# Second attention: the row tiles of the maximum pass in the opposite order

### What does this kernel compute?

```python
def _L1_attn_ref(X, W_q, W_k, W_v, W_o):
    Xr = rope(X)
    ...
    scores = jnp.einsum('bghsd,bgtd->bghst', Q, K) / jnp.sqrt(jnp.float32(D_K))
    mask = jnp.triu(jnp.ones((s, s), dtype=scores.dtype), k=1) * -1000000000.0
    attn = jax.nn.softmax(scores + mask, axis=-1)
    out = jnp.einsum('bghst,bgtd->bghsd', attn, V)
    ...
    return out @ W_o.T
...
x = x + _layernorm(_L1_attn_ref(_layernorm(x, axis=-1), ...), axis=-1)
```

### What does the change do?

In the causal (second) attention the maximum pass takes row tile t instead of NT - 1 - t: a unit with t = 0 now has 128 keys beside 512 queries, and one with t = 3 has 512 keys beside 128 queries. The non-causal first attention keeps its order. `opening`, which runs 8 units of the maximum pass alone, takes the same new order.

```diff
+            def row_tile(t):
+                return t if causal else NT - 1 - t
+
...
                 def score(b, u, j):
...
                     g, t = divmod(u, NT)
-                    h, i = g * HG + j, NT - 1 - t
+                    h, i = g * HG + j, row_tile(t)
...
                 def mask(u, j, piece):
 
                     g, t = divmod(u, NT)
-                    i = NT - 1 - t
+                    i = row_tile(t)
...
                 def maximum(b, u, j):
                     g, t = divmod(u, NT)
-                    i = NT - 1 - t
+                    i = row_tile(t)
```

### Where does the old version spend its time?

The page is one execution under the profiler, slowest core; times in us unless marked ns, Lnnn a source line. Parts: engine busy times, 40 slices in busy tenths (PEclk is TensorE's granted clock), DMA queues, the critical chain, the costliest instruction groups (busy, mean ns, idle before and its releaser), DMA issues.

```text
span 1154.8 us, 23160 instructions
## 1 busy us (share of the span) xinstructions
PE 966.6 (84%) x8129; PEld 469.8 (41%) x8129; DVE 881.9 (76%) x1977; ACT 697.0 (60%) x1415; POOL 579.6 (50%) x711
## 2 busy tenths in 40 slices
PE   1699999989899999429999865899989999998763
PEld 0123323323232332218887642445444444454442
DVE  4889989798978886337779876777777787678496
ACT  1278877677767787307777622755656556567641
POOL 1423446675848362542153755847668664311154
PEclk9899999899989998859999975988989889899886
DMA  7455362626344423216787642221121321200011
GB/s 207 102 156 162 130 193 97 200 98 184 119 157 133 143 86 126 85 59 194 249 260 229 202 140 64 69 57 56 53 59 40 86 61 29 78 3 3 1 28 46
DMA packets 86940, 128.30 MB, mean 111 GB/s; under 512 B 12324, under 2 KB 59684, under 8 KB 85796
## 3 DMA queue, kind: packets, MB, share of 16 engines
q1 hardware_dynamic: 82728, 118.42, 34.1%
q0 software_dynamic: 4096, 8.40, 2.4%
HBM read 64.13 MB, written 62.13 MB: 109 GB/s over the span
## 4 chain that ended last, share of the span: by engine, by line
PE 29%; DVE 10%; POOL 9%; issue 4%; ACT 3%; DMA 1%; SPq 0%; POOLq 0%; DVEq 0%; ACTq 0%
PE PV L484 5%; PE PS L1184 3%; PE PS L1186 3%; PE PS L1185 3%; PE PS L527 3%; DVE MX L689 3%; PE PS L497 2%; DVE stat L248 2%; PE PS L507 1%; POOL XN L277 1%; ACT arena L629 1%; PE PM L447 1%; POOL rstd L272 1%; PE PS L537 1%; PE PV L1195 1%
## 5 line engine op out<-in xcount | busy, mean ns | idle before, releaser
L689 DVE TENSOR_REDUCE MX<-PS 128x2 f32<-128x1024 f32 (+3 forms) x512 | 517.7, 1017 | 144.2 <-PE PS L537 81.7
L629 ACT ACTIVATE arena<-PS 128x512 f32<-128x512 f32 (+3 forms) x1024 | 476.6, 518 | 203.1 <-PE PS L507 110.9
L527 PE MATMUL PS<-ops 48*128 48x512 bf16 (+3 forms) x1024 | 312.0, 368 | 48.3 <-DVE MX L689 27.0
L497 PE MATMUL PS<-ops 50*128 50x512 bf16 (+3 forms) x1024 | 315.8, 362 | 32.8 <-DMA ops<-MT 16.6
L484 PE MATMUL PV<-arena,VO 128*32 128x512 f32 (+3 forms) x2048 | 252.7, 568 | 1.2 <-ACT arena L629 1.2
L527 PEld LDWEIGHTS PS<-ops 48*128 48x128 bf16 x1024 | 82.3, 96 | 278.8 <-issue 180.8
L269 POOL TENSOR_TENSOR ve<-mv,eps 128x4 f32<-128x4 f32 x56 | 15.0, 268 | 257.3 <-DVE mv L257 256.7
L497 PEld LDWEIGHTS PS<-ops 50*128 50x128 bf16 x1024 | 88.1, 94 | 114.2 <-ACT arena L629 70.2
L537 PE MATMUL PS<-W 64*128 64x64 bf16 x1024 | 109.2, 199 | 0.0
L507 PE MATMUL PS<-W 64*128 64x64 bf16 x1024 | 107.5, 196 | 0.0
L507 PEld LDWEIGHTS PS<-W 64*128 64x128 bf16 x1024 | 89.2, 100 | 18.9 <-issue 3.9
(11 more groups left out here) (176 smaller groups left out, 1605.5 us busy)
## 6 DMA issues: line engine op xcount, KB each, us to landing
WB<-expert_weights SPq DMA_DIRECT2D x46, 512.0 KB, 5.0
grouped_rows<-RT SPq DMA_DIRECT2D x80, 256.0 KB, 2.7
ops<-scratch_q SPq DMA_DIRECT2D x64, 192.0 KB, 3.8
expert_weights<-WST SPq DMA_DIRECT2D x8, 1024.0 KB, 7.0
scratch_q<-SPL SPq DMA_DIRECT2D x16, 384.0 KB, 2.6
ops<-scratch_k SPq DMA_DIRECT2D x32, 192.0 KB, 4.2
ZTK<-grouped_rows SPq DMA_DIRECT2D x23, 256.0 KB, 4.5
grouped_rows<-YOUT SPq DMA_DIRECT2D x23, 256.0 KB, 4.1
```

The lines of the kernel that those rows point to most:

```text
L497: return pe.matmul(ONE_B[j][:, q0(t):T], KO[r, b % 2, keys_at(h), t * 128:(t + 1) * 128], QO[r, b % 2, h // 2, q0(t):T], start=True, stop= ...
L527: return pe.matmul(PAIR_A[j // 2][:, at:at + keys(i)], QO[r, b % 2, h // 2, i * 128:(i + 1) * 128], KO[r, b % 2, keys_at(h), 0:keys(i)], s ...
L629: nc.scalar.activation(P[:, u % 4, 2 * half + j, q0(t):T], ONE_B[j][:, q0(t):T], ACT.Exp).then_inc(S["p_ready"], 1)
L689: nc.vector.tensor_reduce(MX[:, b % 2, g, i, :].rearrange("p (r k) -> p r k", r=2)[:, :, j // 2], PAIR_A[j // 2].rearrange("p (r s) -> p r ...
```

### What were the times without the change?

| what | value |
|---|---|
| time, median of 3 runs | 1156.0 us (1154.29 to 1157.29) |
| the profiled execution: its own time, its span | 1156.58 us, 1154.8 us |
| busy: PE, DVE, ACT, POOL | 84%, 76%, 60%, 50% |
| 850 to 1000 us, L689 maximum of two heads, 128x1024 / 128x768 / 128x512 / 128x256 | 1214 / 954 / 682 / 423 ns |
| 850 to 1000 us, L629 exponent of one head, 128x512 / 128x384 / 128x256 / 128x128 | 609 / 489 / 382 / 272 ns |
| 880 to 920 us, of 40 us: PE, DVE, ACT busy; granted clock | 35.86, 31.11, 23.76 us; 0.87 |

### Did it help?

New time over old: 1.0137, so slower.

The kernel after takes 1172.56 us (median of 4, 1162.71 to 1173.03), the kernel before 1155.14 us in the same comparison: ratio 1.0137, 95% interval 1.0106 to 1.0168, so 12 to 19 us slower. Its profiled execution took 1172.18 us with a span of 1170.4 us.

A forecast was written before the change was run, and what follows sets the result against it. The prediction took TensorE as close to setting the pace in the second attention. Wider pairs added 24 us, a little more at the lowered clock, and mismatched heavy units a few us: 1183 us, range 1160 to 1205.

The forecast's parts named there:

- a few us: Second attention: heavy exponent and heavy maximum units delay TensorE in different units, buffers reaching one unit ahead; a few us more.
- a pair costs about its wider member: Second attention, TensorE: paired scores start together, so the wider sets the time; 0.82 to 1.02 us, 24 us in all.
- price for equal pairs: TensorE's time from pair to pair: 0.13 us at 128 columns, 0.18 at 256, estimated 0.23 at 384, 0.28 at 512.
- The faster case: Second attention: waits for maxima vanish, wider pairs hide behind ScalarE, time falls to about 1130 us; chance of faster 0.15.

### Why the prediction had the direction and not the reason

**What was measured.** The kernel is 1.4% slower (1172.56 us after 1155.14 us), nearly all of it in the second attention. In the two traces that attention took 384.5 us from its first unit with exponents to its last instead of 372.1, 12.4 us more, at the same granted clock (0.905 and 0.904). The forecast was 1183 us, slower, with most of the loss from one term. That term turned out to be nothing, and the one that was put at "a few us" carried the loss; that the time still fell into the range of 1160 to 1205 us was luck.

**The term that failed: "a pair costs about its wider member", 24 us.** The prediction took from equal pairs that two scores start together, and concluded that a narrow score beside a wide one saves nothing, so that four unit kinds cost 1.02 us instead of 0.82 for each pair. Its price for equal pairs was right: from one pair of 512 columns to the next the trace before shows the 0.28 us that it had estimated. But equal pairs can't tell "the wider member" from "each half of the array's rows has its own stream", and the second is what happens. In each half unit the first head's two scores, for the maxima and for the exponents, go to one half of the rows, the second head's two to the other half, in opposite order. After the change each half of the rows gets one long and one short score, and a new long one starts 0.13 us after the other long one, in the rows that the short one has left. The Trainium skill, TensorEngine Tiling (Array Packing), section Key Properties, says that tiles operate independently and can run their matmuls in parallel; by that rule the trace agrees, with 0.13 us between two 512-column scores. Over t = 0 to 3 half units took 0.66, 0.55, 0.45 and 0.34 us in the old order and 0.50 us each in the new one: 2.00 us either way. These times go with the columns that one half of the rows has to stream, masks included: 1280, 1024, 768 and 512 in the old order, 896 in all four in the new one, the same 3584. With all maxima and exponents cut to 128 columns, and TensorE's work left whole, the new order took 1126.62 us and the old one 1124.64 us.

**The term that carries the loss: the long pieces no longer fall together.** The prediction had it as "a few us" on top. The main cause of the slower kernel is that the new order moves maxima and scores out of the units with long exponents and into those with short ones. PSUM buffers reach one unit ahead on one side and half a unit on the other, so a unit lasts about as long as its slowest engine, and short work elsewhere in it is not carried over. Mean time of a unit in the two traces, from its first exponent score to the next unit's, with VectorE's and ScalarE's busy time in it, worked out from the timeline from 720 to 1050 us:

| queries in the unit | before: us, DVE, ACT | after: us, DVE, ACT | change |
|---|---|---|---|
| t = 0, 512 | 3.64, 3.15, 2.60 | 3.45, 2.84, 2.54 | -0.19 |
| t = 1, 384 | 3.22, 1.96, 1.84 | 3.14, 1.30, 1.89 | -0.08 |
| t = 2, 256 | 2.68, 2.14, 1.59 | 2.81, 2.18, 1.58 | +0.13 |
| t = 3, 128 | 1.94, 1.52, 1.03 | 2.51, 2.46, 1.06 | +0.57 |

TensorE has matmuls in flight for all of the unit with t = 1 and 99% of that with t = 2 in both traces, so it sets the pace there. In the unit with t = 3 it was busy for 92% of the time before and is for 85% after.

The sum is +0.43 us, and 32 groups make 14 us of the 15.6 by which the spans of the two traces differ. The shortest unit now has two maxima over 1024 columns to do (1.215 us each), and VectorE is busy for 2.46 of its 2.51 us; TensorE finds its buffer taken. The unit with long exponents has lost 0.16 us of TensorE time in each half and two thirds of VectorE's maximum time, and gives back only 0.19 us, probably because its four exponents of 0.61 us and the copy of the outputs (0.61 us) are still there.

**Taking the mismatch away takes the cost away.** The executions of one kernel differ with their granted clock, so the costs here are estimates at equal clock, from straight lines of time against mean granted clock through the executions. The new order costs 12 to 13 us with everything in place (against each of three sets of executions of the kernel before), 6.4 us (within 2.2) with the maxima all cut to 128 keys, and 0.1 us (within 1.9) with the exponents cut as well. By the plain medians the last two are 4.6 us (1144.38 against 1139.79) and 2.0 us, each no larger than its own uncertainty.

**How the loss splits.** With only the maxima moved the kernel was 0.55% slower (0.27 to 0.83), 8.2 us at equal clock, and the weight loads' waits for a maximum went from 30.4 to 61.0 us in 340; after the whole change they are 60.0 us. With only the scores moved it was 0.86% slower (0.61 to 1.12), 7.3 us at equal clock. No wider pair is to blame, since TensorE's sum is unchanged. In that trace t = 3 rose from 1.94 to 2.44 us, while t = 0 fell from 3.64 to 3.35 us; but only some 0.3 us of the rise is in every group. In the last group of a sequence t = 3 took 3.31 us instead of 2.06, because the next sequence's first exponent score waits there for the DMA that brings the row maxima (11.5 us of such waits in 340, 4.8 before, 1.3 after the whole change). So what moving the scores adds to the loss of the whole change is not shown; the part of the maxima is, by their waits.

**The faster case named in the prediction** was that waits for maxima vanish when heavy units no longer coincide. They moved to the short units and doubled: 29.0 us of weight loads' waits in 150 instead of 12.0.

**What stays open.** The table puts nearly all of the loss into t = 3. Moving t = 0 and t = 3 alone fits it (10.1 us at equal clock, where the table gives 12), but moving t = 1 and t = 2 alone cost 5.6 us, where the table gives 2. How the two middle units cost that much isn't settled: in that kernel's trace their own means fell or hardly rose (3.07 and 2.73 us), while t = 0 rose from 3.64 to 3.82 and t = 3 from 1.94 to 2.05 us. The parts also add up to more than the whole, 15 to 16 us against 12 to 13.

### What carries over to other kernels?

Where engines work in step over shallow buffers, put the long pieces of all of them into the same step: the time is close to the sum of each step's slowest engine. Here evening out "large beside small" lengthened the shortest step by 0.57 us and shortened the longest by 0.19 us. Before costing a pair that shares TensorE by rows as its wider member, look at what the next matmul of the other row half does; equal pairs in a trace can't answer that.

### What did the runs show of the hardware?

- Row halves of TensorE run ahead of one another. In the program the second head's maximum score stands ahead of the first head's exponent score; in the half unit after the change that begins at 874.97 us that exponent score starts at 875.09 us, in the rows that a score of 128 columns has left, and the maximum score, which goes to the rows still busy with 512 columns, at 875.26 us. In the trace with short maxima and exponents it was so in all 21 such half units that ran without a wait.
- A half unit of scores took the time of the columns in one half of the rows, not of the wider member of each pair: 0.34 us at 512 columns, 0.50 at 896 and 0.66 at 1280, masks included.
- The granted clock differs between executions of one kernel and moves the time: the kernel after took 1162.71 us at a mean granted clock of 0.912, and 1172.18 to 1173.03 us at 0.894 to 0.898. Within every kernel with 10 executions or more, 0.01 of clock went with 4.7 to 8.5 us (straight lines through the executions). Whether a change of order itself moves the clock is not shown; the means of the kernels here lie between 0.898 and 0.910. Half per cents between kernels here need that many executions, and the split of the loss into parts is no finer than about 3 us.
